# Layer 0 of a two-layer graph attention network: one more tile of every even head compared by VectorE

### Which function is being tuned?

```python
seq = (x @ W_seq).reshape(N, H, DH)                    # N = 2048, H = 16, DH = 32
score1 = jnp.einsum('nhd,d->hn', seq, a1)
score2 = jnp.einsum('nhd,d->hn', seq, a2)
scores = score1[:, :, None] + score2[:, None, :]
scores = jax.nn.leaky_relu(scores, negative_slope=0.2)
scores = scores + (1.0 - adj)[None, :, :] * MASK_VAL
attn = jax.nn.softmax(scores, axis=-1)
hidden = jnp.einsum('hij,jhd->ihd', attn, seq).reshape(N, D_IN)
hidden = hidden @ W_out + b_out
return jax.nn.elu(hidden)
```

### What does the change do?

In layer 0, VectorE compares tile 11 of every even head as well; ScalarE compares 12 tiles there instead of 13. In `head` this compare comes while chunk 4 is handled, between its `masks` and its `rest`.

```diff
-            attend(0, "a0", 16, 32, 1, (0,), ((3, 7, 15), (3, 7, 15)), (1,), v0, prefetch=prefetch,
+            attend(0, "a0", 16, 32, 1, (0,), ((3, 7, 11, 15), (3, 7, 15)), (1,), v0, prefetch=prefetch,
```

### What did one profiled run look like?

The page is one execution under the profiler, slowest core; times in us unless marked ns, Lnnn a source line. Parts: engine busy times, 40 slices in busy tenths (PEclk is TensorE's granted clock), DMA queues, the critical chain, the costliest instruction groups (busy, mean ns, idle before and its releaser), DMA issues. The chain is left out here.

```text
span 1082.0 us, 32103 instructions
## 1 busy us (share of the span) xinstructions
PE 1047.3 (97%) x14146; PEld 1017.8 (94%) x14146; DVE 937.7 (87%) x1115; ACT 803.1 (74%) x735; POOL 85.9 (8%) x108
## 2 busy tenths in 40 slices
PE   8998999999999999999899989999999999999797
PEld 8888999999999999999799889999999999999685
DVE  4878999999999999997977669889898898986666
ACT  4667999999999999993333379596696966962553
POOL 1110011111111111100022310000000000000000
PEclk9998999999999999999999999999999999999999
DMA  9844111111111111101222111010100001000412
GB/s 364 320 174 164 41 41 42 42 41 41 42 58 63 42 41 41 41 3 32 88 88 71 48 43 40 2 40 2 41 33 9 40 1 41 26 16 21 156 59 98
DMA packets 20799, 70.19 MB, mean 65 GB/s; under 512 B 1856, under 2 KB 2496, under 8 KB 15680
## 3 DMA queue, kind: packets, MB, share of 16 engines
q1 hardware_dynamic: 20000, 67.12, 17.0%
q10 hardware_dynamic: 672, 1.11, 0.3%
HBM read 59.64 MB, written 8.59 MB: 63 GB/s over the span
## 5 line engine op out<-in xcount | busy, mean ns | idle before, releaser
L627 PE MATMUL ps<-a0parts,a0t_buf 128*128 128x99 bf16 (+1 forms) x4096 | 402.0, 213 | 2.6 <-DVE sums L418 0.9
L269 ACT ACTIVATE a0t_buf<-s,a0shift 128x2048 int8<-128x2048 f32 x207 | 393.7, 1989 | 2.7 <-ACT a0shift L252 2.5
L627 PEld LDWEIGHTS ps<-a0parts,a0t_buf 128*128 128x128 fp8e4 x4096 | 379.1, 96 | 4.5 <-issue 4.5
L627 PE MATMUL ps<-a1parts,a1t_buf 128*128 128x195 bf16 x2048 | 361.9, 250 | 0.3 <-issue 0.3
L628 PE MATMUL ps<-a1parts,a1u_buf 128*128 128x195 bf16 x2048 | 361.9, 249 | 0.0
L628 PE MATMUL ps<-a0parts,a0u_buf 128*128 128x99 bf16 x3584 | 332.2, 207 | 0.0
L628 PEld LDWEIGHTS ps<-a0parts,a0u_buf 128*128 128x128 fp8e4 x3584 | 329.9, 96 | 0.0
L269 ACT ACTIVATE a1t_buf<-s,a1shift 128x1024 int8<-128x1024 f32 x253 | 264.7, 1135 | 1.3 <-ACT a1shift L255 1.2
L627 PEld LDWEIGHTS ps<-a1parts,a1t_buf 128*128 128x128 fp8e4 x2048 | 197.0, 96 | 0.4 <-issue 0.4
L628 PEld LDWEIGHTS ps<-a1parts,a1u_buf 128*128 128x128 fp8e4 x2048 | 196.8, 96 | 0.0
L385 DVE TENSOR_TENSOR a0t_buf<-a0t_buf,mask 128x2048 uint16<-128x2048 uint16 x128 | 155.2, 1213 | 1.0 <-DVEq L342 0.2
(11 more groups left out here) (191 smaller groups left out, 1327.2 us busy)
## 6 DMA issues: line engine op xcount, KB each, us to landing
s<-s_rows SPq DMA_DIRECT2D x22, 1024.0 KB, 4.7
t_adj<-in_adj_t SPq DMA_DIRECT2D x16, 1024.0 KB, 6.7
t_xs<-in_x SPq DMA_DIRECT2D x16, 256.0 KB, 4.5
m_xs<-in_x SPq DMA_DIRECT2D x16, 256.0 KB, 2.8
x<-m_xs SPq DMA_DIRECT2D x16, 256.0 KB, 2.0
mask<-x SPq DMA_DIRECT2D x4, 1024.0 KB, 9.4
out<-mask SPq DMA_DIRECT2D x8, 512.0 KB, 2.8
t_wt<-in_wt_seq ACTq DMA_DIRECT2D x1, 1024.0 KB, 8.1
```

The source lines that it names most:

```text
L269: act.activation(t_buf[:, half, jt, :].bitcast(i8), s1[:, b, half * QN:(half + 1) * QN], ACT.Sign if mean is not None else ACT.Identity, b ...
L627: nc.tensor.matmul(out_t, t_tile, t_values, start=(jt == 0 and first_in_bank), stop=False)
```

### How long did it take before?

| | |
|---|---|
| median of three runs | 1088.02 us |
| the profiled execution | 1084.15 us, its span 1082.0 us |
| TensorE, VectorE, ScalarE busy, whole span | 97%, 87%, 74% |
| the same in 220 to 260 us (layer 0) | 39.67, 39.51, 39.81 of 40 us |
| ScalarE's compares of layer 0 | 207 recorded, 393.7 us busy |
| VectorE's compares of layer 0 | 49 recorded, mean 1280 ns |

### Faster or slower?

New time over old: 1.008, so slower.

The changed kernel has a median of 1095.41 us (1093.75 to 1097.44, six runs); the kernel before, in six runs, one of 1088.38 us. The ratio is 1.008, with a 95% interval of 1.0061 to 1.01: the change makes the kernel slower. The medians lie 7.0 us apart; the ratio makes it 8.7 us, with an interval of 6.6 to 10.9 us.

A forecast was written before the change was run, and what follows sets the result against it. The prediction took VectorE to bound layer 0, at 25.26 us a head. Eight even heads, each longer by 2.34 - 1.25 = 1.09 us, add 8.7 us, with layer 1 unchanged: 1096.7 us, between 1092.5 and 1100 us.

The forecast's parts named there:

- VectorE sets the pace: Layer 0: VectorE runs back to back, names no wait and needs 25.26 us a head, so added work shows in the time.
- margin over ScalarE: Layer 0: ScalarE needs 0.23 us a head less than VectorE, 25.03 against 25.26 us.
- the sum: Layer 0: eight even heads, each 1.09 us longer, make 8.7 us; layer 1 doesn't change; 1096.7 us in all.
- ScalarE is quicker: Layer 0: ScalarE needs 25.03 us a head and works ahead; taking about 1.9 us from every even head shortens nothing.
- The price of one compare: Even heads, between chunk 4's mask and shift: the distance grows from 1.25 to 2.34 us, so 1.09 us a compare.
- The other side: Layer 0: TensorE sets the pace, the compare fills VectorE's slack, time stays 1088 us; chance of within 0.5% 0.11.

### Why was the prediction right?

The main cause: in layer 0 VectorE sets the pace, and the change gives it eight more compares, each of which lengthens an even head by 1.1 us, while the engine that it relieves, ScalarE, wasn't holding anything up. VectorE's stretch from the first to the last copy of a head's shift grew from 382.8 to 391.5 us, 8.7 us, and the kernel's median went from 1088.38 to 1095.41 us. With VectorE's part of the change alone the kernel took 1094.56 us and that stretch again 391.5 us; with ScalarE's part alone it took 1087.73 us, beside 1087.31 us before, and the stretch 383.0 us.

- That VectorE sets the pace was read from its rows: one distance between the same steps of two neighbouring heads, 25.26 us, and no named wait. The conclusion held. With a compare less in seven even heads VectorE does show waits, of 0.44 us at the drain, so where it waits the rows say so, and before they said nothing. The size was a little off: 25.26 us is the shorter of two alternating distances, 25.35 and 25.26 us, so VectorE takes 25.30 us a head and its margin over ScalarE is 0.27 us, not 0.23. Nothing in the sum hung on it.
- That ScalarE is quicker, at 25.03 us a head, and its relief worthless, held too. With seven of its compares left out and nothing else changed, VectorE's stretch stayed as it was (383.0 us beside 382.8). In the changed kernel ScalarE waits 1.1 to 1.8 us a head for TensorE to free tiles, where it had waited for almost nothing. In a pair of heads that is 2.86 us, more than the 1.9 us it was relieved of, since it also waits for VectorE's longer pair.
- ScalarE's rows before were as evenly spaced as VectorE's, 25.03 us from head to head, and named no longer wait than 0.2 us. So even spacing alone didn't single VectorE out; that its time per head was the longer one did.
- The Trainium skill's page "Perfetto Trace Analysis", section "Identifying the Most-Contended Engine", says that for VectorE and ScalarE the bottleneck is to be found by the share of busy time, and that the engine with the highest is to be worked on first. This trace doesn't bear that out: in 220 to 260 us before, ScalarE was busy 39.81 of 40 us and VectorE 39.51, and yet leaving out seven of ScalarE's compares changed nothing that can be told from noise (ratio 1.0007, interval 0.9986 to 1.0028). Here the time per head and the waits decided.
- The price of one compare was forecast as 1.09 us, less than the compare's own 1.28 us, because a shift that comes right after its mask starts 1.25 us behind it, while an instruction that doesn't need the mask starts 1.14 us behind. The trace shows just this: 2.34 us from mask to shift with the compare between, as forecast, and an even head of 26.42 us instead of 25.35, 1.07 us more.
- The Trainium skill's page "VectorE: DVE Perf Modes", section "The DRAIN you can't avoid", reports that a series of copies takes as long with a semaphore after each as with one after the last. For the pairs of this kernel the trace shows a difference: an instruction that waits for the mask right before it starts 1.25 us behind it, one that doesn't 1.14 us; and behind a compare, a mask that reads its bytes starts 1.32 us later (273.48 to 274.80 us in the trace before), a shift that doesn't need them 1.20 us (267.35 to 268.55 us). The measurement decides, and those 0.11 us are why the compare came cheaper than its distance of 1.20 us to the next instruction. That the wait itself makes the difference is read from these pairs; no run varied the wait alone.
- The sum was 8 x 1.09 = 8.7 us, and 1096.7 us in all. VectorE's stretch grew by 8.7 us in the trace. The median of the changed kernel is 1.3 us below the forecast, and the medians differ by 7.0 us, less than the sum; single runs of the kernel before differ by more than these gaps (1085.83 to 1091.85 us). That the ratio of 1.008 makes 8.7 us too, to the tenth, is luck: its interval is 6.6 to 10.9 us.
- The other side was that TensorE sets the pace. The prediction gave it a small chance without measuring TensorE's own time per head. It doesn't set the pace, but it was close: with VectorE relieved, TensorE takes over at 24.97 us a head, only 0.33 us behind VectorE's 25.30 us (half a pair of 50.61). That is why relieving VectorE by 1.2 us in seven heads gave only about 3 us (1084.4 us), and about 5 us with ScalarE relieved as well (1082.28 us), while burdening it cost the full price. The second relief is hardly worth anything in layer 0: TensorE's products of the layer ran for 408.1 us before, 404.6 us with VectorE relieved and 404.2 us with both. The intervals of the two runs overlap, so no gain beyond that is shown.

### What carries over to other kernels?

Where several engines are all 99% busy, compare what each needs for one round of the loop, and look for the one that needs the longest and names no wait. Here work moved onto that engine was paid in full, and work taken from one that ran ahead of it was worth nothing. Even spacing alone is no sign: an engine with slack can be just as regular while it works ahead. Price a moved instruction by the distance between starts at a place where it already stands between the same neighbours, not by its length; a compare was worth 1.07 us at one place and 1.21 us at another. And look how far behind the next engine stands: here a gain on VectorE ended after 0.33 us a head, while the one compare more was paid whole.

### What did the runs show that was not expected?

How evenly these three engines were balanced: 25.30 us a head on VectorE, 25.03 on ScalarE, and 24.97 on TensorE once VectorE was relieved, so that relieving two of them moved the kernel by only half a per cent (1082.28 against 1087.31 us). And a wait need not show at the engine that was relieved or in the head that was shortened: with a compare less in the even heads, it was the odd head that grew, from 25.26 to 25.80 us, since the drain that waits for the even head's products falls into it.
